# Second cross attention: the subtraction of the row maxima by matmuls of 32 rows instead of 64

## The diff under test

For the second cross attention (call 1) `mrow` holds the maxima on partitions 0, 32, 64 and 96, filled by four DMAs for each batch in place of two, and `one_rows` has ones on the same four. The fourth term leaves the score units. Instead, `score_maxima` issues four matmuls of 32 rows for a pair of units: quarter r takes the head half r // 2 and goes to the PSUM bank r. It comes after all other terms of both units, so `sc_ps` of the first unit is raised behind the second unit's terms too. In the loop it stands between the last term of the second unit and the last maximum matmul of the turn. The wait for `mrow` moves there with it.

```diff
--- before.py
+++ after.py
@@ -311,6 +311,9 @@
 
         READY_L1 = 8 * TILES
 
+        def rows_of_maxima(g):
+            return 32 * min(g, BATCH) + 64 * max(0, g - BATCH)
+
         def q_half(tile, t, b, h2):
             return tile[64 * t:64 * t + 64, b, 8 * h2:8 * h2 + 8, :].rearrange("p h q -> p (h q)")
 
@@ -374,8 +377,8 @@
                 sp.wait_ge(negT_ready, g + 1)
                 if call == 0 and b == 1:
                     sp.wait_ge(ql_ready, HEADS)
-                for t in range(2):
-                    dst = Qh[64 * t:64 * t + 1, b, :, :] if call == 0 else mrow[64 * t:64 * t + 1, b % 2, :, :]
+                for t in range(2 + 2 * call):
+                    dst = Qh[64 * t:64 * t + 1, b, :, :] if call == 0 else mrow[32 * t:32 * t + 1, b % 2, :, :]
                     sp.dma_start(dst.rearrange("a h q -> a (h q)").rearrange("a (r p) -> a r p", p=128).bitcast(f32),
                                  negT[:, :].bitcast(f32)).then_inc(mrow_loaded, 16)
 
@@ -517,8 +520,9 @@
             seq(pool.memset(ones64[:, :], 1.0))
             seq(pool.memset(one_rows[:, :].bitcast(f32), 0.0))
             seq(pool.memset(sel[:, :, :], 0.0))
+            for r in range(4):
+                seq(pool.memset(one_rows[32 * r:32 * r + 1, :].bitcast(f32), 1.0))
             for t in range(2):
-                seq(pool.memset(one_rows[64 * t:64 * t + 1, :].bitcast(f32), 1.0))
                 seq(pool.memset(sel[64 * t:64 * t + 1, 0, 64 * t:64 * t + 64], 1.0))
                 seq(pool.memset(sel[64 * t + 32:64 * t + 33, 1, 64 * t:64 * t + 64], 1.0))
             seq(pool.memset(XX[:, :, :, 0:1], 1.0))
@@ -1006,7 +1010,7 @@
                     g = b + BATCH * call
                     v.wait_ge(negT_ps, g + 1)
                     if g:
-                        v.wait_ge(mrow_loaded, 32 * g)
+                        v.wait_ge(mrow_loaded, rows_of_maxima(g))
                     v.tensor_copy(negT[:, :], PS[0:HQ_TILES, 4, 0:128]).then_inc(negT_ready, 1)
 
                 def invert(b):
@@ -1389,7 +1393,7 @@
                 ins.then_inc(kt_ps, 1)
 
             def cross(call):
-                TERMS = 3 + call
+                TERMS = 3
 
                 def first_queries():
 
@@ -1461,17 +1465,29 @@
                             pe.wait_ge(ql_ready, HEADS * (call + 1))
                     if n == 0 and u + UNITS * BATCH * call >= 2:
                         pe.wait_ge(p_ready, u + UNITS * BATCH * call - 1)
-                    if u % UNITS == 0 and n == (1, 3)[call]:
-                        pe.wait_ge(mrow_loaded, 32 * (g + 1))
+                    if u % UNITS == 0 and n == 1 and call == 0:
+                        pe.wait_ge(mrow_loaded, rows_of_maxima(g + 1))
                     for t in order:
-                        lhs = ((Kh, b % 3), (Kl, b % 2), (Kh, b % 3), None)[n]
-                        q = (Ql, Qh, Qh, mrow)[n]
+                        lhs = ((Kh, b % 3), (Kl, b % 2), (Kh, b % 3))[n]
+                        q = (Ql, Qh, Qh)[n]
                         ins = pe.matmul(PS[0:KP, 2 * h2 + t, 0:HALF],
-                                        lhs[0][64 * t:64 * t + 64, lhs[1], i * KP:(i + 1) * KP] if lhs
-                                        else one_rows[64 * t:64 * t + 64, :],
-                                        q_half(q, t, b if lhs else b % 2, h2), start=n == 0, stop=n == TERMS - 1)
-                    if n == TERMS - 1:
+                                        lhs[0][64 * t:64 * t + 64, lhs[1], i * KP:(i + 1) * KP],
+                                        q_half(q, t, b, h2), start=n == 0, stop=call == 0 and n == TERMS - 1)
+                    if call == 0 and n == TERMS - 1:
                         ins.then_inc(sc_ps, 1)
+
+                def score_maxima(u):
+
+                    b = u // UNITS
+                    if u % UNITS == 0:
+                        pe.wait_ge(mrow_loaded, rows_of_maxima(b + BATCH * call + 1))
+                    for r in range(4):
+                        row = slice(32 * r, 32 * r + 32)
+                        h = 8 * (r // 2)
+                        ins = pe.matmul(PS[0:KP, r, 0:HALF], one_rows[row, :],
+                                        mrow[row, b % 2, h:h + 8, :].rearrange("p h q -> p (h q)"), start=False, stop=True)
+                        if r % 2:
+                            ins.then_inc(sc_ps, 1)
 
                 def score(u):
                     for n in range(TERMS):
@@ -1525,6 +1541,8 @@
                     both_maxima(1, m)
                 score(0)
                 score(1)
+                if call == 1:
+                    score_maxima(0)
                 def maximum_half(k, t):
                     nb, m = half_slots(k)
                     if nb < BATCH and m < CHUNKS:
@@ -1550,6 +1568,8 @@
                     maximum_half(2 * n + 1, 0)
                     if not last:
                         score_term(second, TERMS - 1, (1, 0))
+                        if call == 1:
+                            score_maxima(first)
                     maximum_half(2 * n + 1, 1)
                     if call == 1 and n:
                         denominators(n - 1)
```

## What the kernel has to compute

```python
x = x + _L0_xattn_ref(...)   # self attention, cross attention, MLP
x = x + _L0_ffn_ref(...)     # mixture of 8 experts
x = x + _L1_xattn_ref(...)   # the cross attention of the change
x = x + _L1_ffn_ref(...)     # self attention, mixture of 8 experts

def _L1_xattn_ref(q, kv, Wq, Wk, Wv, Wo, bo):      # q 8 x 56 x 128, kv 8 x 1500 x 64
    scale = HEAD_DIM ** (-0.5)                     # 16 heads of 64
    qh = (q @ Wq).reshape(B, N, NUM_HEADS, HEAD_DIM).transpose(0, 2, 1, 3)
    kh = (kv @ Wk).reshape(B, M, NUM_HEADS, HEAD_DIM).transpose(0, 2, 1, 3)
    vh = (kv @ Wv).reshape(B, M, NUM_HEADS, HEAD_DIM).transpose(0, 2, 1, 3)
    scores = jnp.einsum('bhnd,bhmd->bhnm', qh, kh) * scale
    attn = jax.nn.softmax(scores, axis=-1)
    out = jnp.einsum('bhnm,bhmd->bhnd', attn, vh)
    return out.transpose(0, 2, 1, 3).reshape(B, N, INNER) @ Wo + bo
```

## Baseline

| What | Value |
|---|---|
| Time, median of three | 876.51 us |
| Profiled execution | 877.86 us, span 875.9 us |
| PE (TensorE matmul) busy, whole kernel | 789.1 us, 90% of the span |
| VectorE, ScalarE, GpSimd busy, whole kernel | 52%, 43%, 30% |
| PE busy, 503 to 670 us (loop of the second cross attention) | 167.00 of 167.00 us, granted clock 1.00 |
| VectorE, ScalarE, GpSimd busy in that stretch | 94.28, 77.89, 92.09 us |
| PE busy, 670 to 706 us (end of the loop) | 36.00 of 36.00 us, granted clock 1.00 |

### Profiler output for the unedited kernel

How to read it: one execution, slowest core, us unless ns; L and a number is a source line. 1 busy time by engine, 2 the same in 40 slices (tenths; PEclk the granted TensorE clock), 3 DMA queues, 4 the chain that set the end, 5 groups by cost and what they waited for, 6 DMA issues and landing times.

```text
span 875.9 us, 13472 instructions
## 1 busy us (share of the span) xinstructions
PE 789.1 (90%) x5056; PEld 525.1 (60%) x5056; DVE 454.1 (52%) x1122; ACT 374.7 (43%) x747; POOL 266.2 (30%) x198
## 2 busy tenths in 40 slices
PE   2889868999999997889998999999999978899994
PEld 1468644555555553579996555555555536588883
DVE  5592785656666542366553855655556113615224
ACT  1565227454555553213223844444444521671331
POOL 2651046022222000202222754555555412301110
PEclk9975765799999999669999999999999987755998
DMA  5400020000000000201331000011100000002110
GB/s 196 128 1 1 1 58 1 1 1 12 13 12 12 12 12 12 100 20 37 104 77 36 19 19 12 19 29 31 30 13 7 17 1 0 1 1 73 48 60 23
DMA packets 23992, 27.37 MB, mean 31 GB/s; under 512 B 8958, under 2 KB 15590, under 8 KB 23934
## 3 DMA queue, kind: packets, MB, share of 16 engines
q1 hardware_dynamic: 23933, 26.59, 10.0%
HBM read 26.13 MB, written 0.28 MB: 30 GB/s over the span
## 4 chain that ended last, share of the span: by engine, by line
PE 77%; DVE 12%; ACT 7%; issue 3%; DMA 1%; SPq 0%; ACTq 0%; DVEq 0%
PE PS L1489 18%; PE PS L1469 15%; PE PS L1439 8%; PE PS L1612 7%; PE PS L1627 6%; PE PS L1276 5%; PE PS L1501 3%; PE PS L1335 3%; PE PS L1287 3%; DVE mx L998 2%; ACT arena L664 2%; PE PS L1309 2%; PE PS L1258 2%; PE PS L1327 1%; PE PS L1265 1%
## 5 line engine op out<-in xcount | busy, mean ns | idle before, releaser
L998 DVE TENSOR_REDUCE mx<-PS 128x1 f32<-128x500 f32 (+2 forms) x352 | 211.9, 648 | 122.2 <-PE PS L1439 120.8
L736 ACT ACTIVATE P<-PS 125x896 f32<-125x896 f32 x192 | 171.4, 917 | 183.3 <-PE PS L1469 179.7
L589 POOL TENSOR_TENSOR sums<-P 125x896 f32<-125x896 f32 x48 | 102.7, 2139 | 96.3 <-ACT P L736 96.3
L1439 PE MATMUL PS<-Kh,Qh 64*128 64x500 f32 (+1 forms) x448 | 126.7, 385 | 3.7 <-DVE Ql L982 1.6
L1439 PEld LDWEIGHTS PS<-Kh,Qh 64*128 64x128 f32 x448 | 69.3, 194 | 74.0 <-issue 43.7
L1469 PE MATMUL PS<-Ql,Kh 64*125 64x448 f32 x384 | 97.9, 401 | 0.0
L615 POOL TENSOR_TENSOR wl<-we,wh 128x1024 fp32r<-128x1024 f32 (+1 forms) x16 | 30.0, 1879 | 213.8 <-DVE wh L1093 213.8
L1489 PE MATMUL PS<-P,craw 125*64 125x448 f32 x384 | 82.8, 552 | 0.0
L1489 PE MATMUL PS<-P,XX 125*64 125x448 f32 x384 | 82.5, 552 | 0.0
L1469 PE MATMUL PS<-Qh,Kh 64*125 64x448 f32 x384 | 80.4, 368 | 0.0
L1469 PE MATMUL PS<-Qh,Kl 64*125 64x448 f32 x384 | 74.2, 370 | 0.4 <-DMA Qh<-negT 0.4
(11 more groups left out here) (214 smaller groups left out, 1195.9 us busy)
## 6 DMA issues: line engine op xcount, KB each, us to landing
we<-in_W SPq DMA_DIRECT2D x16, 256.0 KB, 2.8
rden<-inverses SPq DMA_DIRECT2D x28, 112.0 KB, 2.8
craw<-in_ctx SPq DMA_DIRECT2D x1, 3000.0 KB
Y<-in_ctxT SPq DMA_DIRECT2D x8, 375.0 KB, 2.9
we<-in_gp SPq DMA_DIRECT2D x8, 256.0 KB, 2.7
we<-in_up SPq DMA_DIRECT2D x8, 256.0 KB, 3.2
we<-in_dp SPq DMA_DIRECT2D x8, 256.0 KB, 2.7
wA<-in_a_li SPq DMA_DIRECT2D x3, 256.0 KB, 6.1
```

Source lines behind the costliest of these rows:

```text
L589: pool.tensor_tensor(sums[:, n % 2], P[:, n % 2, :, 0, :], P[:, n % 2, :, 1, :], ALU.add) \
L736: sc.activation(P[:, n % 2, h2, :, :], PS[0:KP, 2 * h2:2 * h2 + 2, 0:HALF], ACT.Exp, scale=scale) \
L998: v.tensor_reduce(dst, src, AX.X, ALU.max).then_inc(max_read[t], 1)
L1439: ins = pe.matmul(PS[:, max_bank(b, m, t), k * n:(k + 1) * n], q[:, r * 128:(r + 1) * 128], Kh[64 * t:64 * t + 64, b % 3, o:o + n], start= ...
```

## A guess before measuring

TensorE, its matmuls without a gap, was taken to set the pace in the second cross attention. 876.5 + 8.8 (shape changes) - 0.6 (seven pairs) - 0.6 (shorter last maxima) + 1.0 (start) = 885, taken as 884 us, range 867 to 887.

## On the chip

Run time went up by 2.1%.

The changed kernel takes 897.31 us in the median against 877.03 us for the kernel before, measured side by side: a ratio of 1.0213, 95% interval 1.0176 to 1.0250. It is slower: the medians lie 20.3 us apart, the ratio stands for 18.7 us, and the span of the profiled execution grew by 18.9 us, from 875.9 to 894.8.

What follows compares the result with a forecast made beforehand.

Steps and rivals of the forecast that it cites:

- the price of a change of shape: Second cross attention, TensorE: two more changes between 64 and 32 rows cost 0.22 us in each of 40 pairs, 8.8 us.
- The seven pairs without maximum matmuls: Pairs of score units in the second cross attention: each keeps 0.20 less 0.11 us, a gain of 0.6 us in all.
- That no slot is saved: Pairs with maximum matmuls: if quarters need both halves idle, last term and last maximum matmul stand alone; ten slots as before.
- That the quarters run four at a time: Maxima terms of a pair: two slots become one of four quarter matmuls, a slot being 0.20 us.
- The start of the stage: First pair of the second cross attention: waits about 1 us more, with four DMAs for two at 0.79 us each.
- the shorter last maximum of each batch: Last maximum matmul of each batch in the second cross attention: being shorter, it gives 0.6 us.
- The strongest other side: TensorE's halves start out of program order; 32-row matmuls join without a stop, saving 47 x 0.20 us: 868 us; faster 0.35.
- That the other engines have slack: Second cross attention: VectorE, ScalarE and GpSimd have slack in every pair; first unit's sc_ps may come 0.8 us later.

## Review

### Why the prediction was wrong

It gave 884 us, 867 to 887, slower with a chance of 0.48; measured were 897.31 us. The direction and the mechanism were right, the size was not; and the direction was given little more weight than its opposite (faster had 0.35).

**The main cause.** In the loop of the second cross attention TensorE never rests (before the change it is busy for 167.00 of 167.00 us), and each change of the shape of its matmuls costs it 0.20 us at full clock. The change puts four matmuls of 32 rows between matmuls of 64 rows, two such changes more in most pairs of score units, and saves no slot there. Some 40 of the 48 pairs have maximum matmuls among their terms, and the ordinary ones of these went from 4.45 to 4.87 us. The run that shows it: the kernel before, with nothing but one term of each pair cut from 64 to 32 rows, in its old place, took 897.8 against 873.7 us, its pair 4.84 us. The changed kernel with 64 rows back, and everything else of the change kept, took 879.5 us, its pair 4.46 us.

**The step that failed: the price of a change of shape.** It was read as 0.11 us, the excess of one slot next to a foreign shape over the usual 0.20. But such a slot stands on either side of each change: the last one of the old shape lasts 0.10 us longer, and the first one of the new shape does too. Both kinds of excess were in the trace of before, one behind a change (the first slot behind the full-height matmuls, 606.79 to 607.10) and one ahead of a change (the last slot ahead of the denominators, 683.36 to 683.67); the prediction took either for the whole price of a change. With one term of each pair cut to 32 rows the three steps around it were 0.29, 0.40 and 0.31 us in place of 0.20 each: 0.39 us for two changes. At 0.20 the term is 40 pairs x 0.40 = 16 us, not 8.8. The seven pairs without maximum matmuls, put at a gain of 0.6 us, gain nothing, since a slot saved and a change added are both 0.20 us; they took 3.99 us before and after.

The Trainium skill, TensorEngine Tiling (Array Packing), section Key Properties, says that changing the tiling mode, and not just the tile, drains TensorE. The traces agree: the first matmul of the new shape starts 0.29 to 0.30 us behind the start of the last slot of the old one, where a slot of the same shape follows at 0.20. With the slot behind the change they put 0.20 us on each change between 64 and 32 rows.

**That no slot is saved** was right. The quarters need both halves of the array, so the last score term ends alone and the last maximum matmul runs alone behind them; the two used to run side by side with other work. A pair kept ten slots.

**That the quarters run four at a time** in one slot was right. With each of them issued twice, eight took 0.61 us and four 0.40: the second four cost 0.21 us.

**The start of the stage** was put at 1 us and cost 3.3. The first maxima now come by four DMAs, in 3.11 us of issue instead of 1.61, both units are released only behind them, and TensorE's next scores wait for ScalarE's exponentials. Nearly all of it runs at half clock, 1.2 GHz: the granted clock was 0.50 from 499 to 509 us, before the change only from 497 to about 500.5 us. In both kernels the clock fell after TensorE had waited for the maxima, 0.45 us ahead of their transposition and 0.37 us behind it. With 64 rows in the new place the start took 3.2 us more than before as well, at a granted clock of 0.50 for nearly as long, so the place, the late release, the DMAs and the longer stretch at half clock make it together; they were not taken apart.

**The sum** of the corrected terms is 16 + 0 + 3.3, less about 1 us for the shorter last maximum of each batch (its pair grew by 0.31 us, from 4.35 to 4.66, where the others grew by 0.42 on average): 18 us, against 18.9 in the profiled executions.

**The strongest other side**, that the 32-row matmuls join the overlap of the halves with no stop, did not come about: the quarters began 0.30 us after the start of the last slot ahead of them, not 0.20.

**That the other engines have slack** held for the changed kernel. With VectorE's reads of the maximum scores halved it took 897.2 against 876.7 us, no faster than with full reads. But with the quarters moved behind the last maximum matmul, that matmul came up 1.56 us into the pair, not 2.29, and waited 0.29 us for VectorE's read of its bank: 893.0 against 873.7 us. With the reads halved there too, the pair fell to 4.46 us and the kernel to 880.0 against 876.7 us.

### What to carry to other kernels

Count changes of shape before columns: on a TensorE that never waits, four matmuls of 32 rows save 0.20 us as one slot and give it back at the first change of shape they bring, and both edges of each change have to be counted. By these figures they can pay only where the stretch next to them has their shape already or is long; no run here tries either. Before a matmul is moved ahead in such a loop, look at when the bank that it writes is read: slack of a reader is a matter of place, not of its share of busy time.

### What the runs showed of the hardware that was not expected

Two matmuls of 32 rows on partitions 0 and 64 cost a change of shape against 64-row matmuls on the same partitions as four quarters do (0.39 us for two changes), so it is the number of rows and not the use of other quarters that counts.

The two halves of the array start their matmuls out of program order by a little. The trace of before has it already (607.10 ahead of 607.12). In the kernel with 64 rows in the new place the subtraction in half 1 (590.19) began before the last term in half 0 (590.21), which the program issues first. The Trainium skill, TensorE: Matmul & The Clock Gate, section "Part 3: Packing small matmuls", states that matmuls start in program order; these traces differ from that by 0.02 us, and the measurement decides. Where the quarters stood in that place, all of them waited for both halves.
